# Attention and a routed feed-forward on one core: an earlier copy of the sums, 39 expert tiles instead of 40, gates carried with the gathered rows, and a scatter that accumulates

## What was changed

1. Attention (ACT): at `kc == 1`, `half == 1` the copy of the previous unit's sums is issued before the exponential instead of after it.
2. Start-up: the stores of the first two parts of Q and K are issued before the store of the mask factors, and `part1(2)`, `rest(3)` and one mask argument change places with their neighbours.
3. `ET`, the number of expert tiles, is 39 instead of 40; the loops leave out the 40th.
4. The gates are stored beside the rows of the first norm (which become 130 wide), arrive with the gathered rows, are picked for each row on DVE (`row_gate`), and scale the expert's result when ACT copies it from its bank.
5. x after the first norm is also stored into a second tensor `z_dram`, and the scatter adds into it (`compute_op=ALU.add`). Each tile's scatter waits until that of the tile before has landed. The tail loads one row for each token; its multiplications and additions are gone.

```diff
-ET = 2 * T // TW + NE
-EB = ET * TW // P
+ET = (2 * T + NE * (TW - 1)) // TW
+EB = -(-ET // XR) * XR * TW // P
...
-        x1_dram = dram("first_norm", (T, H))
-        y_dram = dram("expert_rows", (2 * T + ET * TW, H))
+        x1_dram = dram("first_norm", (T, H + 2))
+        z_dram = dram("second_sum", (T + EB * P, H))
...
# SyncE
-            sp.wait_ge(S["factors_ready"], 1)
-            sp.dma_start(fac_dram, fac16[:].rearrange("p s n f t -> p s (n f) t")).then_inc(S["f_stored"], 16)
...
             for b in range(2):
                 store_parts(b)
+            sp.wait_ge(S["factors_ready"], 1)
+            sp.dma_start(fac_dram, fac16[:].rearrange("p s n f t -> p s (n f) t")).then_inc(S["f_stored"], 16)
...
-                sp.dma_start(x1_dram[b * L:(b + 2) * L, :].rearrange("(t p) c -> p t c", p=P),
+                sp.dma_start(x1_dram[b * L:(b + 2) * L, 0:H].rearrange("(t p) c -> p t c", p=P),
                              x1[:, 4 * b:4 * b + 8, :]).then_inc(S["x1_stored"], 16)
+                sp.dma_start(z_dram[b * L:(b + 2) * L, :].rearrange("(t p) c -> p t c", p=P),
+                             x1[:, 4 * b:4 * b + 8, :]).then_inc(S["z_stored"], 16)
+            sp.wait_ge(S["gates_ready"], 1)
+            sp.dma_start(x1_dram[:, H:].rearrange("(t p) c -> p t c", p=P), gatew).then_inc(S["gates_stored"], 16)
 
             for r in range(XR):
-                sp.wait_ge(s2["y_scattered"][r], 32 * (ET // XR))
+                sp.wait_ge(s2["y_scattered"][r], 32 * ((ET - 1 - r) // XR + 1))
             for k in range(NT // YT):
-                wait(sp, S["z_ready"], k - 3)
-                for s in range(2):
-                    at = s * T + k * YT * P
-                    sp.dma_start(yg[k % 4][s], y_dram[at:at + YT * P, :].rearrange("(t p) c -> p t c", p=P)
-                                 ).then_inc(s2["yg_loaded"][k % 4], 16)
+                at = k * YT * P
+                sp.dma_start(zg[k], z_dram[at:at + YT * P, :].rearrange("(t p) c -> p t c", p=P)
+                             ).then_inc(s2["zg_loaded"][k], 16)
...
# TensorE
-                if k in (4, 9):
-                    first_arg(4 + k // 9)
+                if k in (4, 12):
+                    first_arg(4 + k // 12)
...
# ScalarE
                 part0(b)
+                part1(b - 1)
                 if b == 3:
                     sines()
-                part1(b - 1)
...
+                            if kc == 1 and half == 1 and not (peeled and u == 0):
+                                copy_sums(u - 1, (r + 1) % 2, g, r)
                             act.wait_ge(S["st_ready"], 2 * n + half + 1)
                             A(probs[kc][:, half * 1024:(half + 1) * 1024], st[half][:], ACT.Exp, scale=TPMS
                               ).then_inc(S["exp_done"], 1)
-                            if kc == 1 and half == 1 and not (peeled and u == 0):
-                                copy_sums(u - 1, (r + 1) % 2, g, r)
...
                 act.wait_ge(S["down_done"], 2 * i + 2)
-                nc.scalar.copy(yo[r].rearrange("p (n c) -> p n c", n=2),
-                               yp[:].rearrange("p (n c) -> p n c", n=2)[:, :, 0:H]).then_inc(S["yo_ready"], 1)
+                act.wait_ge(S["gate_ready"], i + 1)
+                for n in range(2):
+                    last = A(yo[r][:, n * H:(n + 1) * H], yp[:, 512 * n:512 * n + H], ACT.Copy,
+                             scale=rowgate[:, r, n:n + 1])
+                last.then_inc(S["yo_ready"], 1)
...
# GpSimd
             pool.wait_ge(S["x1_stored"], 16 * B // 2)
+            pool.wait_ge(S["z_stored"], 16 * B // 2)
+            pool.wait_ge(S["gates_stored"], 16)
...
                     wait_alone(pool, S["pool_turn"], S["yo_ready"], i + 1)
+                    if r or not (peeled and i == 0):
+                        wait_alone(pool, S["pool_turn"], s2["y_scattered"][(r - 1) % XR], 32 * (g + (1 if r else 0)))
                     for n in range(2):
                         nc.gpsimd.indirect_dma_start(
-                            y_dram, bass.IndirectOffsetOnAxis(ap=sidx[r][:, n:n + 1].bitcast(U32), axis=0),
-                            yo[r][:, n * H:(n + 1) * H], None).then_inc(s2["y_scattered"][r], 16)
-
-            loop(pool, 0, ET // XR, expert, True)
-
-            for k in range(NT // YT):
-                pool.wait_ge(s2["yg_loaded"][k % 4], 32 * (k // 4 + 1))
-                nc.gpsimd.tensor_tensor(
-                    yg[k % 4][1], yg[k % 4][1],
-                    gatew[:, NT + YT * k:NT + YT * (k + 1)].unsqueeze(2).broadcast_to([P, YT, H]), ALU.mult
-                ).then_inc(S["y1_ready"], 1)
-                pool.wait_ge(S["y1_ready"], 2 * k + 1)
-                nc.gpsimd.tensor_tensor(yg[k % 4][1], yg[k % 4][1], x1[:, YT * k:YT * (k + 1), :], ALU.add
-                                        ).then_inc(S["y1_ready"], 1)
+                            z_dram, bass.IndirectOffsetOnAxis(ap=sidx[r][:, n:n + 1].bitcast(U32), axis=0),
+                            yo[r][:, n * H:(n + 1) * H], None, compute_op=ALU.add).then_inc(s2["y_scattered"][r], 16)
+
+            loop(pool, 0, (ET + XR - 1) // XR, expert, True)
...
# VectorE
             def take_source(r, i):
 
                 wait(dve, S["xT_ready"], i - XR + 1)
+                V.tensor_copy(whichr[:, r].rearrange("p n s -> p (n s)"),
+                              which[:].rearrange("p e s -> p (e s)")[:, bass.ds(4 * i, 4)])
                 V.tensor_copy(gidx[r], source[:, bass.ds(2 * i, 2)]).then_inc(S["meta_ready"], 1)
...
+            def row_gate(r, i):
+
+                dve.wait_ge(S["xT_ready"], i + 1)
+                V.tensor_tensor(picked[:, r], xs[r][:, :, H:], whichr[:, r], ALU.mult).then_inc(S["pick_ready"], 1)
+                dve.wait_ge(S["pick_ready"], i + 1)
+                wait(dve, S["yo_ready"], i - XR + 1)
+                V.tensor_tensor(rowgate[:, r], picked[:, r, :, 0], picked[:, r, :, 1], ALU.add
+                                ).then_inc(S["gate_ready"], 1)
...
                     h_mul(0, i)
+                    if not (peeled and i + 1 >= ET):
+                        row_gate((r + 1) % XR, i + 1)
                     h_mul(1, i)
...
             def add_up(k):
-                dve.wait_ge(s2["yg_loaded"][k % 4], 32 * (k // 4 + 1))
-                dve.wait_ge(S["y1_ready"], 2 * k + 2)
+                dve.wait_ge(s2["zg_loaded"][k], 16)
                 for t in range(YT * k, YT * (k + 1)):
-                    last = V.scalar_tensor_tensor(z_all[:, t, :], yg[k % 4][0][:, t % YT, :], gatew[:, t:t + 1],
-                                                  yg[k % 4][1][:, t % YT, :], ALU.mult, ALU.add)
-                last.then_inc(S["z_ready"], 1)
-                dve.wait_ge(S["z_ready"], k + 1)
-                for t in range(YT * k, YT * (k + 1)):
-                    last = V.bn_stats(stats[:, t, :], z_all[:, t, :])
+                    last = V.bn_stats(stats[:, t, :], zg[k][:, t % YT, :])
                 link(last)
                 moments(k, YT, "z_stats")
```

More of the change, by code:

```diff
@@ L32 @@
 RING = 4
+XR = 4
 TW = 2 * P
-ET = 2 * T // TW + NE
-EB = ET * TW // P
-XR = 4
+ET = (2 * T + NE * (TW - 1)) // TW
+EB = -(-ET // XR) * XR * TW // P
 AHEAD = 4
@@ L115, in build @@
         RC += 2 * EB
-        place, tile_of, gatew = (arena[:, RC + 2 * NT * k:RC + 2 * NT * (k + 1)] for k in range(3))
+        place, tile_of, gates = (arena[:, RC + 2 * NT * k:RC + 2 * NT * (k + 1)] for k in range(3))
+        gatew = gates.rearrange("p (t s) -> p t s", s=2)
         pos_i, pos_m, pos_d = (arena[:, RC + 2 * NT * k:RC + 2 * NT * (k + 1)].bitcast(I32) for k in range(3, 6))
@@ L131, in build @@
         cmp = spare[:, 11 * 256:11 * 256 + ET * NE].rearrange("p (t e) -> p t e", e=NE)
-        xs = [[spare[:, 3400 + H * (2 * i + n):3400 + H * (2 * i + n + 1)] for n in range(2)] for i in range(XR)]
+        XW = H + 2
+        xs = [spare[:, 3400 + 2 * XW * i:3400 + 2 * XW * (i + 1)].rearrange("p (n c) -> p n c", n=2) for i in range(XR)]
         v_cur = [sb(f"v_cur{i}", [P, NT, HD + 1]) for i in range(2)]
@@ L168, in build @@
                  (arena[:, 5120:6656], arena[:, 6656:8192], wup[:, 0:1536], wup[:, 1536:3072])]
-        z_all = tok_tiles(wgate[:])
-        yg = [[tok_tiles(wup[:, YT * H * (2 * i + s):YT * H * (2 * i + s + 1)]) for s in range(2)] for i in range(4)]
+        zg = [tok_tiles(wup[:, YT * H * i:YT * H * (i + 1)]) for i in range(NT // YT)]
         wqkvo = sb("wqkvo", [P, 4, H])
@@ L209, in build @@
         edp = sb("edp", [P, NT])
+        which = sb("which", [P, EB, 2])
+        whichr = sb("whichr", [P, XR, 2, 2])
+        picked = sb("picked", [P, XR, 2, 2])
+        rowgate = sb("rowgate", [P, XR, 2])
         banks = [ctx.enter_context(nc.psum_tensor(f"bank{i}", [P, 1024], F32)) for i in range(4)]
@@ L223, in build @@
         den_loaded rden_ready bc_ready aT_ready y_ready resid_ready stats_done mv_done sd_ready
```

(56 more changed lines are left out.)

## The computation

```python
# attention
scores = einsum('bhqd,bhkd->bhqk', Q, K) / scale + 0.3 * log(mask + 1e-6)
x = layernorm(x + (softmax(scores) @ V).merge_heads() @ Wo + bo)
# experts
logits = xf @ wg.T + bg                        # (4096, 8)
vals, idx = top_k(logits, 2)
weights = softmax(masked)                      # zero but for the two chosen
for e in range(8):
    g = xf @ Wgate[e].T;  u = xf @ Wup[e].T    # hidden 512
    out = out + (g * sigmoid(g) * u) @ Wdown[e].T * weights[:, e:e + 1]
x = layernorm(x + out)
```

## The kernel as it stood

| | before |
|---|---|
| median of 3 runs | 870.53 us (869.97 to 871.02) |
| the profiled execution | 869.94 us, its span 868.0 us |
| PE busy (matmul) | 708.2 us, 82% |
| DVE busy | 549.6 us, 63% |
| ACT busy | 533.7 us, 61% |
| POOL busy | 489.9 us, 56% |
| mean granted clock of TensorE | 0.909 |

### One profiled run, no edit

One profiled execution on the slowest core, in us unless ns is written; L12 is line 12 of the kernel. 1 busy time (PEld: TensorE's weight loads), 2 busy tenths in 40 slices (PEclk: granted clock), 3 DMA queues, 4 the chain that ended last, 5 costly groups with the idle time before them and its releaser, 6 DMA issues.

```text
span 868.0 us, 17940 instructions
## 1 busy us (share of the span) xinstructions
PE 708.2 (82%) x5188; PEld 341.7 (39%) x5189; DVE 549.6 (63%) x1199; ACT 533.7 (61%) x705; POOL 489.9 (56%) x384
## 2 busy tenths in 40 slices
PE   6676999999999999999999994734599999998700
PEld 2411222222222222222222222623498888887700
DVE  5694877787877877777777604969334343433366
ACT  5533888888888888888888767722243433333315
POOL 4572564646455564646556716107577777777562
PEclk9856999999999999999999997855799999999955
DMA  4654564232332323232232212300111211113154
GB/s 131 205 174 144 185 213 123 69 83 65 80 77 69 75 67 78 63 84 72 75 74 70 53 32 77 116 25 0 36 51 53 51 51 52 51 48 51 43 170 121
DMA packets 56246, 72.85 MB, mean 84 GB/s; under 512 B 14036, under 2 KB 37076, under 8 KB 55828
## 3 DMA queue, kind: packets, MB, share of 16 engines
q1 hardware_dynamic: 50228, 60.48, 24.4%
q0 software_dynamic: 5120, 10.50, 4.6%
q10 hardware_dynamic: 864, 1.45, 0.6%
HBM read 36.77 MB, written 18.58 MB: 64 GB/s over the span
## 4 chain that ended last, share of the span: by engine, by line
PE 64%; DVE 11%; DMA 7%; ACT 6%; issue 6%; POOL 4%; SPq 1%; ACTq 0%; POOLq 0%; DVEq 0%
PE bank L487 14%; PE bank L504 13%; PE bank L495 13%; PE bank L641 11%; PE bank L654 6%; PE bank L430 2%; ACT o_sb L767 2%; DVE wgate L1256 2%; DMA v_all<-first_norm,arena 2%; DMA fac<-mask_factors 2%; DVE arena L1187 2%; ACT arena L786 1%; POOL v_all L921 1%; DVE arena L1190 1%; DVE mask L1227 1%
## 5 line engine op out<-in xcount | busy, mean ns | idle before, releaser
L1014 DVE TENSOR_REDUCE neg_max<-bank 128x1 f32<-128x512 f32 x512 | 330.2, 686 | 104.0 <-PE bank L422 103.1
L754 ACT ACTIVATE arena<-bank 128x1024 f32<-128x1024 f32 x256 | 260.9, 1024 | 88.6 <-PE bank L495 74.9
L865 POOL TENSOR_TENSOR l_buf<-e_buf,l_buf 128x1024 f32<-128x1024 f32 x32 | 75.2, 2351 | 174.1 <-ACT e_buf L714 174.1
L422 PE MATMUL bank<-arena 48*128 48x512 bf16 x512 | 167.3, 398 | 5.0 <-DVE neg_max L1014 3.6
L504 PE MATMUL bank<-arena 50*128 50x512 bf16 x512 | 155.2, 383 | 0.0
L487 PE MATMUL bank<-arena,v_cur 128*9 128x512 f32 x1024 | 133.9, 594 | 20.4 <-ACT o_sb L767 20.2
L495 PE MATMUL bank<-mask,fold 128*64 128x512 f16 x1024 | 137.4, 388 | 8.7 <-DMA arena<-m_parts 8.1
L1227 DVE SCALAR_TENSOR_TENSOR mask<-bank,mask 128x512 f32<-128x512 f32 x80 | 55.4, 692 | 116.3 <-ACT mask L819 116.3
L641 PE MATMUL bank<-e_buf,arena 128*128 128x256 f16 x960 | 120.0, 276 | 9.9 <-DVE mask L1227 6.2
L641 PEld LDWEIGHTS bank<-e_buf,arena 128*128 x960 | 93.6, 99 | 24.5 <-issue 13.3
L819 ACT ACTIVATE mask<-bank 128x512 f32<-128x512 f32 x80 | 47.8, 597 | 88.0 <-PE bank L641 88.0
(11 more groups left out here) (178 smaller groups left out, 737.8 us busy)
## 6 DMA issues: line engine op xcount, KB each, us to landing
mask<-arena SPq DMA_DIRECT2D x128, 128.0 KB, 2.3
arena<-qk_parts SPq DMA_DIRECT2D x60, 96.0 KB
wup<-expert_rows SPq DMA_DIRECT2D x16, 256.0 KB, 3.2
arena<-qk_parts SPq DMA_DIRECT2D x60, 64.0 KB
qk_parts<-arena SPq DMA_DIRECT2D x4, 768.0 KB, 5.5
qk_parts<-wup SPq DMA_DIRECT2D x4, 768.0 KB, 5.8
head_outputs<-o_sb SPq DMA_DIRECT2D x128, 18.0 KB
arena<-qk_parts SPq DMA_DIRECT2D x68, 32.0 KB
```

What stands on the lines that cost most here:

```text
L422: mm(sm[c % 2], qs[r][0:MROW, b * L + c * P:b * L + (c + 1) * P], ks[r][0:MROW, b * L:(b + 1) * L], start=True, stop=True).then_inc(S["sm_ ...
L754: A(probs[kc][:, half * 1024:(half + 1) * 1024], st[half][:], ACT.Exp, scale=TPMS).then_inc(S["exp_done"], 1)
L865: nc.gpsimd.tensor_tensor(l_buf[:], e_buf[par][:], l_buf[:], ALU.subtract).then_inc(S["mask_sub"], 1)
L1014: V.tensor_reduce(neg_max[:, r, c16:c16 + 1], sm[c16 % 2], AX.X, ALU.max, negate=True).then_inc(S["sm_done"], 1)
```

## On the chip

Change in run time: +1.4%.

| | before | after |
|---|---|---|
| median | 870.54 us (869.97 to 871.02, 4 runs) | 882.89 us (882.13 to 883.72, 4 runs) |
| ratio of after to before | | 1.0142 [1.0125, 1.016] |
| span of the profiled execution | 868.0 us | 881.9 us |
| POOL busy | 489.9 us | 518.4 us |
| first gather begins | 610.4 us | 591.9 us |

The account below looks back on a forecast made before the run. PE's wait for the sums' bank was taken to bound attention, POOL the expert stage, with a separate tail; -14 -2 -5 +25 -17 = -13 us gave 857.5 us, range 836 to 885 us, mostly from the scatter's landing.

Parts of the forecast that it names:

- POOL holds the expert stage: Expert stage: POOL, not PE, sets the pace; two gathers and two scatters with pauses take about 5.15 us a tile.
- The tile left out: Expert stage: one tile fewer on POOL, minus 5 us.
- The accumulating scatter and the wait between tiles: Expert stage: accumulating write lands 0.7 us later; with wait and bookkeeping 0.65 us exposed on each of 38 tiles, plus 25 us.
- the rival: Expert stage: scatter landing 4.1 us after issue exposes 1.55 us per tile, 59 us, time 891 us; chance of slower 0.28.
- the bookkeeping: Expert stage: work that goes with the extra wait, counted within the 0.65 us exposed per tile.
- The copy of the sums: Attention: copy moved ahead of an exp fills PE's gap, 0.45 us over 31 units, minus 14 us; ceiling 21 us.
- the start-up: Start-up: reordering brings minus 2 us.
- The delay of the following exp: Attention: the 0.58 us copy moved ahead of the exp delays that exp by about 0.16 us.
- The tail: After the last scatter's landing: half the loads, POOL's multiply and add, and DVE's combine go; 26 us remain, minus 17 us.
- Gates, scaled copies and the extra stores: Scaled copies on ACT and small DVE operations lie off POOL's path; extra stores land before the routing table: 0, at worst a few us.

## Review

### Why the time rose where it was forecast to fall

**The main cause.** The accumulating scatter takes POOL 1.60 us to execute where the plain one takes 0.99 us, and POOL's DMA instructions, one behind the other, set the pace of the expert stage. A tile has two scatters, so it costs 1.2 us more, and 39 tiles cost 48 us. Three runs show it. The changed kernel with a plain scatter, all else kept, took 831.6 us instead of 882.9. The kernel before with only the scatter made accumulating took 916.1 us instead of 870.4. And the changed kernel with each result in a row of its own, so that no scatter had to wait for another, still took 874.4 us. The profile after shows the mean scatter at 1597 ns, before at 988 ns.

The prediction, point by point:

- *POOL holds the expert stage, at 5.15 us a tile, from two gathers and two scatters near 0.98 us and four pauses of 0.30 us.* Right: tile after tile took 5.15 us before, and 6.4 us after. That is the reason why every part of a microsecond on the scatter counted twice a tile. The tile left out brought 5.1 us in a kernel with that, the copy and the start-up alone: its stage went from 214.9 to 209.8 us.
- *The accumulating scatter and the wait between tiles cost 25 us, 0.65 us a tile, as a landing that the two gathers no longer hide.* This is the step that failed, in its mechanism and its size. It priced only the wait and put the scatter's own execution at the 0.98 us of the plain one, so at no extra cost. The scatter took 1.60 us, which by itself is 48 us; with the plain scatter put back and the wait kept, the stage was 49.6 us shorter. In mid-stage POOL's pauses stayed at 0.30 us: the landing was hidden. The prediction had set a landing that counts from the start of the scatter against the 2.55 us of the gathers behind it. Of the plain scatter's 2.25 us only 1.3 come after POOL is free, of the accumulating one's 3.15 about 1.6; with the 0.7 us until the next scatter begins that is 2.3 us, and two gathers with their pauses take 2.9 us. The wait costs where no gathers follow: three pauses near 2.4 us at the end, 7.2 us in all. Without the wait the stage was 6.1 us shorter.
- *It ends slower if the scatter lands 4.1 us after issue.* The median landing was 3.4 us from the start, and the kernel was slower all the same; the rival had the right side for the wrong reason. Its 1.55 us a tile (4.1 less 2.55) also leaves out the bookkeeping that the 0.65 us contains. It is also luck that 882.9 us lies within the forecast 836 to 885 us: the upper part of that range stood for a long landing, and no landing held POOL before the last tiles.
- *The copy of the sums brings 14 us of a ceiling of 21, the start-up 2 us.* The copy was sized low. From the first matmul of its loop to the last exp, attention shortened by 17.7 us (444.4 to 426.6), and PE's idle time before the sums fell from 20.4 to 0.1 us. The delay of the following exp, taken off the gain in the prediction, did not come back as a wait of PE's sums. The other kernels with the earlier copy took 423.7, 424.7 and 427.1 us here, so it brought 17 us or more in each. The start-up brought 1.6 us (the first matmul of the loop at 75.9 and then at 74.4). Of both, 18.5 us were left at the first gather, where the traces of the other three lie within 4 us on either side.
- *The tail falls by 17 us to 26 us.* Right: 16.6 us and 26.1 us. The plain scatter in the changed kernel gave 26.0 us too, so this gain comes from the loads that are halved and the sums that are gone.
- *Gates, scaled copies and the extra stores lie off the path.* Right, as far as the runs tell. With a plain scatter and all of these kept, the stage took 214.3 us, 4.5 us more than in the kernel with the first three parts alone, and the 6.7 us of pauses for landings in its last tiles are more than enough for that. The store of the gates was issued at 563.5 us and took at most 7.6 us, the longest landing of its tensor; the first gather began at 591.9 us.

Put together: the earlier copy, the reordered start-up and 39 tiles alone give 844.9 us, 25.4 us less than before, where 21 were forecast. The gates in the rows, the accumulating scatter and its wait add 54.1 us to the expert stage (263.9 against 209.8), where 25 were forecast, and take 16.7 us from the tail (26.1 against 42.8). That is 37.4 us on top, 882.3 us, beside the measured 882.9.

### What to carry to other kernels

Where one engine issues all the indirect DMAs of a stage back to back, its issue time per DMA is the price list, and an option such as accumulation changes that price: take it from a probe, and multiply it by the DMAs of the stage, before any landing is reckoned. Work saved once in a tail (17 us) has to be set against work added in each tile of the engine that paces the loop (1.2 us x 39). And before a latency is set behind an instruction, look where it starts: in this chain a DMA piece starts with the instruction itself.

### What the runs showed of the hardware

- An accumulating indirect scatter of 128 rows of 512 bytes occupied POOL for 1.56 to 1.63 us in three kernels, a plain one for 0.96 to 1.00 us in three others. At the end of the stage, with the previous scatter landed and nothing issued in 2.4 us, it was still 1.56 us, so the longer time is not a wait behind earlier DMAs. The Trainium skill, "DMA: Bandwidth & Descriptors", section "SWDGE vs HWDGE vs iDMA", says that for DMAs issued from GpSimd a core there runs a program that computes the descriptors. The traces agree with a cost of that kind: by the packet counts of that queue, 5,120 for 160 plain DMAs make 32 each, and 13,792 in the kernel after, less 32 for each of 80 gathers, make 144 for each of 78 accumulating scatters. That the longer instruction comes from the larger number is argued and was not tried.

```profile
q0 software_dynamic: 5120, 10.50, 4.6%
```

```profile
q0 software_dynamic: 13792, 10.45, 10.0%
```

- Seen from the start of the instruction, the plain scatter landed after 2.3 us and the accumulating one after 3.4 us (medians); 0.6 of the 1.1 us between them are POOL's own. The same page, section "Anatomy of one DMA — SWDGE (gpsimd) path", fits 2.0 us and the bytes at 436e3 a microsecond, for 64 KB an estimate of 2.15 us: the plain scatter agrees, the accumulating one does not.
- A gather of rows of 520 bytes took POOL 0.97 us beside plain scatters and 0.99 us beside accumulating ones (974 against 994 ns), so the width of 130 instead of 128 cost nothing (973 ns before, and 996 ns for rows of 512 bytes beside accumulating scatters).
